# A transformer layer on eight cores: the denominator broadcast of every second head moves to the upper half of the array's columns

### What is the reference?

```python
def attn(x, Wqkv, bqkv, Wo, bo, gamma, beta):
    q, k, v = split_heads(x @ Wqkv + bqkv)          # 16 heads of 64
    q, k = rope(q), rope(k)
    w = softmax(q @ k.T / sqrt(64))
    h = x + (merge_heads(w @ v) @ Wo + bo)
    return layernorm(h) * gamma + beta

def ffn(x, w1, b1, w2, b2):
    return gelu(x @ w1 + b1) @ w2 + b2              # exact gelu

x = x + attn(layernorm(x), ...)
x = x + ffn(layernorm(x), ...)
```

### What was edited?

The broadcast of an odd head (r = 1, 3) writes partitions 64 to 127 of its bank, with a tile position at column 64 of the array. The copy of that head's values goes to partitions 64 to 127 of `scr_un`, which now has 128 partitions, and the product reads both operands there. Its destination is unchanged: the odd heads' rows of `attn_fm` were partitions 64 to 127 before.

```diff
-        nc.sbuf_tensor("scr_un", [64, 1024], F32, side="right") as scr_un,
+        nc.sbuf_tensor("scr_un", [128, 1024], F32, side="right") as scr_un,
...
         def bc_mm(tensor, r):
+            if r % 2 == 0:
+                return tensor.matmul(
+                    pwv[r][0:64, 0:512], ones_f[0:1, 0:64],
+                    den_sb[0:1, r * 512:r * 512 + 512],
+                    start=True, stop=True)
             return tensor.matmul(
-                pwv[r][0:64, 0:512], ones_f[0:1, 0:64],
+                pwv[r][64:128, 0:512], ones_f[0:1, 0:64],
                 den_sb[0:1, r * 512:r * 512 + 512],
-                start=True, stop=True)
+                start=True, stop=True, tile_position=(0, 64))
...
                     sb.inc("ev3", vector.tensor_copy(
-                        scr_un[0:64, 512:1024], pwv[r0 + 1][0:64, 0:512]))
+                        scr_un[64:128, 512:1024], pwv[r0 + 1][0:64, 0:512]))
...
+                        rows = slice(0, 64) if j == 0 else slice(64, 128)
                         last = vector.tensor_tensor(
-                            dst, scr_un[0:64, j * 512:(j + 1) * 512],
-                            pwv[r][0:64, 0:512], ALU.mult)
+                            dst, scr_un[rows, j * 512:(j + 1) * 512],
+                            pwv[r][rows, 0:512], ALU.mult)
```

### Where does the old version spend its time?

How to read it: one execution, slowest core, us unless ns; L and a number is a source line. 1 busy time by engine, 2 the same in 40 slices (tenths; PEclk the granted TensorE clock), 3 DMA queues, 4 the chain that set the end, 5 groups by cost and what they waited for, 6 DMA issues and landing times. The chain is left out here.

```text
span 2964.2 us, 30809 instructions; the slowest of 8 cores (2955.0 to 2964.2 us)
## 1 busy us (share of the span) xinstructions
PE 2136.1 (72%) x10338; PEld 756.6 (26%) x10338; DVE 622.1 (21%) x853; ACT 1448.8 (49%) x1718; POOL 381.4 (13%) x567
## 2 busy tenths in 40 slices
PE   1245476888888788888898888888543325999998
PEld 1112132332222222222222222222111102443443
DVE  4535597320000000000000000000045540001001
ACT  5611121018777687777877778777522222021120
POOL 1200000003333333331000000000022230000000
PEclk9988798989888898888988889888766667999999
DMA  6622421232222222221000000000112236243331
GB/s 203 192 85 75 128 85 57 72 81 78 82 81 80 93 81 81 75 82 52 1 1 1 1 15 1 1 1 1 64 54 77 79 101 219 89 142 103 110 114 43
DMA packets 124405, 220.72 MB, mean 74 GB/s; under 512 B 59232, under 2 KB 83936, under 8 KB 118880
## 3 DMA queue, kind: packets, MB, share of 16 engines
q0 software_dynamic: 30496, 121.66, 12.4%
q1 hardware_dynamic: 93760, 97.10, 11.3%
HBM read 166.29 MB, written 52.43 MB: 74 GB/s over the span
## 5 line engine op out<-in xcount | busy, mean ns | idle before, releaser
L653 PE MATMUL psc<-q_qc,k_fm 32*128 32x512 bf16 x4096 | 617.1, 407 | 191.2 <-ACT ring L756 95.5
L756 ACT ACTIVATE ring<-psc,negB_t 128x1024 bf16<-128x1024 f32 x512 | 570.5, 1114 | 330.7 <-PE psc L653 327.2
L760 ACT ACTIVATE ring<-psc,negB_t 128x1024 bf16<-128x1024 f32 x512 | 566.8, 1107 | 0.3
L707 PE MATMUL pwvA<-ring,v_tm 128*65 128x512 bf16 x1792 | 497.6, 402 | 9.7 <-DVE attn_fm L786 9.7
L653 PEld LDWEIGHTS psc<-q_qc,k_fm 32*128 32x128 bf16 x4096 | 131.8, 93 | 650.1 <-issue 650.0
L774 DVE COPY scr_un<-pwvA 64x512 f32<-64x512 f32 x32 | 21.8, 682 | 1101.8 <-PE pwvA L721 1100.1
L707 PEld LDWEIGHTS pwvA<-ring,v_tm 128*65 128x65 bf16 x1792 | 168.5, 114 | 317.0 <-issue 230.2
L1166 ACT ACTIVATE h<-pfA,b_pt_s 128x512 bf16<-128x512 f32 x64 | 44.0, 687 | 258.0 <-PE pfA L1134 257.9
L1150 PE MATMUL pfC<-w2bf,h 128*128 128x512 bf16 x512 | 157.2, 390 | 16.2 <-DVE scr L1103 16.2
L417 PE MATMUL psE<-lnbuf,wqk_bf 128*128 128x512 bf16 x384 | 99.0, 404 | 96.2 <-DMA lnbuf<-ln_s 57.6
L1150 PE MATMUL pfD<-w2bf,h 128*128 128x512 bf16 x512 | 156.8, 389 | 0.0
(11 more groups left out here) (132 smaller groups left out, 1899.8 us busy)
## 6 DMA issues: line engine op xcount, KB each, us to landing
wcf<-w POOLq DMA_DIRECT2D x128, 256.0 KB, 2.9
w1bf<-w1b_s POOLq DMA_DIRECT2D x32, 1024.0 KB, 4.9
xt<-x SPq DMA_DIRECT2D x48, 512.0 KB, 4.2
wstg<-wqkv POOLq DMA_DIRECT2D x24, 512.0 KB, 5.8
lnbuf<-ln_s SPq DMA_DIRECT2D x12, 1024.0 KB, 7.7
ln_s<-stg POOLq DMA_DIRECT2D x32, 256.0 KB, 4.7
lnvb<-ln_s SPq DMA_DIRECT2D x32, 256.0 KB, 3.3
w2b_s<-wcb POOLq DMA_DIRECT2D x64, 128.0 KB, 2.0
```

The lines of the kernel that those rows point to most:

```text
L653: return tensor.matmul(psc[:, r * 512:(r + 1) * 512], k_fm[rr, ch * S + kc * 128:ch * S + kc * 128 + 128], q_qc[rr, ch * 512:(ch + 1) * 51 ...
L707: wlast = tensor.matmul(pwv[r][0:VW, 0:512], v_tm[:, kcw * 16 * VW + h * VW: kcw * 16 * VW + h * VW + VW], ring[:, slot + r * 512:slot + ( ...
L756: sb.inc("e3a", scalar.activation(ring[:, slot:slot + 1024], psc[:, 0:1024], AF.Exp, bias=negB_t[:, :], scale=0.125))
L760: sb.inc("e3b", scalar.activation(ring[:, slot + 1024:slot + 2048], psc[:, 1024:2048], AF.Exp, bias=negB_t[:, :], scale=0.125))
```

### What were the times without the change?

| | before |
|---|---|
| time, median of 2 runs | 3052.31 us (3031.89 to 3072.72) |
| the profiled execution's own time | 2966.2 us |
| span of the profile, slowest core (6) | 2964.2 us |
| spans of the 8 cores | 2955.0 to 2964.2 us |
| TensorE busy | 2136.1 us, 72% |
| ScalarE busy | 1448.8 us, 49% |
| VectorE busy | 622.1 us, 21% |
| broadcasts (L660) on TensorE | 128 matmuls, 116.9 us busy, 1066 ns mean |
| VectorE products (L786) | 64, 43.5 us busy, 680 ns mean |

### What was predicted before the run?

TensorE was taken to bound the kernel where the change acts. Gains of 27 us with overlap or zero without were rounded between to 15 us, VectorE at zero, giving 3037 us, range 2980 to 3070 us.

### Did it help?

Run time went down by 1.6%.

The changed kernel took 2919.91 us (median of 11 runs, 2912.25 to 2985.32), the kernel before 2966.22 us (median of 10 runs, 2962.76 to 3072.72). The ratio is 0.9836, with a 95% interval from 0.9824 to 0.9847: 1.6% faster, or 48.6 us of 2966. In some executions of either kernel the cores of one die have a lower granted clock and the time is some per cent longer; medians and ranges count them, ratios leave them out.

What follows compares the result with a forecast made beforehand.

Steps and rivals of the forecast that it cites:

- Step 1: Boundary after a head group's 32 key steps: nearly all engines stop during broadcasts, copies and products; ScalarE idles 10.11 us.
- Step 2: Broadcast pair at a boundary: tiles sharing row 0 but differing in columns overlap, chance about one half; otherwise zero gain.
- Step 3: Broadcast pair at a boundary: three slots instead of four, saving 0.85 us a pair, 27 us (0.9%) over 32 pairs.
- The comparison in the same sentence: Key steps: eight score matmuls take 1.04 us, four value matmuls on all rows 0.98 us; read as roughly five slots.
- Step 4: VectorE at the boundary: same copies and products of 64 partitions by 512 elements, so priced at zero.
- The opposite way that was named: Broadcast pairs: layout changes drain one slot each, 2 x 0.85 us a pair, 54 us, making 3106 us; over 2% slower: 0.04.

### Why was the prediction wrong?

**The forecast** was a gain of 15 us, about half way between no overlap (0) and an overlap of one slot in four (27 us), and from it a time of 3037 us, in a range of 2980 to 3070 us. A slot is the distance from the start of one matmul to the next start on the same columns, 0.85 us for a broadcast. The kernel became 48.6 us faster by the ratio of the runs (0.9836, 0.9824 to 0.9847), more than three times as much, and took 2919.91 us.

**Main cause of the outcome.** Two broadcasts that share a row of the array and differ in columns run side by side in full, so a pair of them takes two slots where it took four. A pair is four matmuls, two for each head. In the changed kernel those of the two heads start within 0.04 us of each other, twice, and the time from the first start of a pair to VectorE's product falls from 3.75 to 2.1 us. Over 32 pairs that is 120.7 to 67.5 us, 53.2 us less; the attention stage became 50.8 us shorter. With all broadcasts placed in the upper columns, so that a pair shares its columns again, the time was that of the kernel before (ratio 0.9993, 0.9975 to 1.0011). With the new places kept and a wait between the two broadcasts, a pair took over 4.1 us and attention was 59.7 us longer than with the overlap. The new place alone brought nothing; two places that run at once brought the whole gain.

**Step 1, where it acts: right.** The boundary between head groups was taken to be a chain in which every wait counts, of TensorE's broadcasts and VectorE's copies and products, with ScalarE idle. The saving in the pairs did arrive: ScalarE's waits for scores fell from 327.2 to 275.0 us.

**Step 2, whether tiles in different columns overlap: left open at one half.** A tile is the part of the array that a matmul uses. No row of the kernel before has two tiles that share their rows and differ in columns, so the trace could not decide it. It was the right thing to be unsure of, but a forecast between two outcomes matches neither. The Trainium skill, page "TensorEngine Tiling (Array Packing)", section "Key Properties", says that different tiles can load weights and multiply in parallel, and its section "Tile-to-Partition Mapping" lists tiles that differ in columns alone. This case's trace agrees: in one pair the even head's first matmul starts at 743.32 us and the odd head's at 743.33.

**Step 3, the step that failed: three slots for a pair instead of four.** The saving of an overlap was sized at one slot, 0.85 us a pair, 27 us in all. It rested on the assumption that matmuls start in their order of issue (head 0 twice, then head 1 twice), so that only head 0's second could run beside head 1's first. The measured saving is 1.66 us a pair, nearly two slots (2 x 0.85 = 1.70): head 1's first matmul does not wait behind head 0's second. The assumption was drawn from the score matmuls, two for each of four heads, whose tiles differ in their rows: eight begin, and the next group begins 1.04 us later, which was read as five slots. The comparison in the same sentence did not give five. Four value matmuls on all rows took 0.99 us (the prediction writes 0.98 for the stretch from 1689.31 to 1690.30), which is 0.25 us each, and 1.04 us is 4.2 of these. It was also a reading of a merged line. Taken apart by narrow windows, the same stretch of the kernel before shows how many score matmuls ran at each moment (windows on TensorE for the line of the score matmuls, core 6: busy time, number of matmuls, clock, DMA):

```profile
1688.27:1688.29 0.02, 0.02 (x2) 1.00 0.00 0
1688.50:1688.52 0.02, 0.02 (x4) 1.00 0.00 0
1688.77:1688.79 0.02, 0.02 (x4) 1.00 0.00 0
1688.99:1689.02 0.03, 0.03 (x4) 1.00 0.00 0
```

Two start at 1688.27; at 1688.50 two more have joined, the first two still draining; then two at 1688.77 and two at 1688.99. That is four starts of two, 0.22 to 0.27 us apart: four slots for eight. The fourth slot and the change to the value matmuls together take 0.32 us, from 1688.99 to 1689.31, about 0.1 us more than a slot. It is plainer behind a boundary, where ScalarE stands idle and TensorE waits for none of its work between the eight (windows for the same line, core 6, weight loads shown too):

```profile
752.52:752.55 0.03, 0.03 (x4) 0.03 (x7) 0.50 0.00 0
752.55:752.85 0.30, 0.30 (x4) 0.11 (x8) 0.50 0.00 0
752.93:752.95 0.02, 0.02 (x8) 0.00 (x0) 0.50 0.00 0
```

The second number in brackets counts weight loads. Four score matmuls start at 752.52 and none until 752.85; by 752.95 the other four have joined: two slots for eight matmuls of four tiles, where starts in the order of issue would have taken five. So the kernel before already held the evidence that two matmuls to a tile, issued one behind the other, pair up with the next tile's. With the kernel before changed only so that the scores of two heads are issued alternately, the group took 1.03 us and TensorE's busy time on them was 616.4 us against 617.1 us, so the order of issue does not matter to them. Read that way, the sum would have been 32 x 1.70 = 54 us for an overlap.

The Trainium skill, page "TensorE: Matmul & The Clock Gate", section "The mechanism", says under "What overlaps and what doesn't" that matmuls start and end in strict program order. By that rule the pair would have three slots. The trace disagrees: in the program the even head's broadcast stands ahead of the odd head's as a whole, and the starts are even, odd (743.32, 743.33), even, odd (744.20, 744.24). Whether the engine takes them out of order or they reach it in another order than the program's isn't visible in the trace, and no run issued the broadcasts in another order.

**Step 4, VectorE at zero: right but for about 2 us.** Its copies and products are as many and as large as before, and were priced at nothing. A product takes 685 ns on average, against 680. The two copies of a pair start 0.70 us apart on average where it was 0.61. The boundaries, first broadcast to last product, became 51.3 us shorter and the pairs within them 53.2 us, which leaves about 2 us lost.

**The clock gave nothing extra.** A boundary has a granted clock of 0.50 (the lower level, 1.2 GHz) before and after. By the clock records of the two traces, attention spends 402.2 us at the lower level before and 351.5 us after (medians of the cores): the 50.7 us that are gone are as long as the whole gain of the stage, 50.8 us, so the time at the upper level did not change. When head 1 alone was moved, half the pairs brought 29 us (24 to 35), about half of the gain, so the effect adds up pair by pair.

**The opposite way that was named**, a drain of a slot whenever the array's layout changes between two broadcasts (54 us slower), did not show: the second head's broadcast starts 0.01 us behind the first one's.

**The level of the forecast, 3037 us, was set wrongly too, and it makes up most of the miss in the time.** It was set from a median of two runs (3052.31 us) although the profiled execution had taken 2966.2 us. All ten times of the kernel before have a median of 2966.22 us, and the two known ones are the highest and the third highest of them: 86 of the 117 us between 3037 and 2919.91. With the right level and the forecast gain of 15 us the number would have been 2951 us, still 31 us above the measured median, and these come from the gain.

### What carries over to other kernels?

Small matmuls that wait for nothing but one another and use at most half of the array's columns can be given different columns, even where they read the same row: two float32 broadcasts of 64 columns took the time of one. It pays where they stand in a chain on which all engines wait (here 32 times 1.66 us), and it asks that the consumer read its operands at the other partitions. Before sizing an overlap from a merged line of a timeline, take the line apart start by start: the distance to the next group also holds the change from one kind of matmul to the next, here some 0.1 us on top of the last slot. And compare like with like: four value matmuls took 0.99 us with the same change behind them, and eight score matmuls 1.04 us.

### What did the runs show of the hardware?

A second weight load and a second matmul on the same row of the array but other columns start while the first matmul runs: in the changed kernel both at 743.33 us, beside a matmul from 743.32. The Trainium skill, page "TensorE: Matmul & The Clock Gate", section "The mechanism", says that a weight load overlaps a running matmul only where the row group differs. This case's traces differ: the load at 743.33 us has the row shared and the columns apart, and in the kernel before, where all broadcasts use one place, a load starts at 749.83 us, at the start of a matmul there that takes 1.06 us.

VectorE's two copies out of PSUM start 0.61 us apart where both write the same partitions, and 0.70 us apart (0.69 to 0.70) where the second writes the other half. Timeline of the kernel before, and then of the one with all broadcasts in the upper columns, whose copies both write partitions 64 to 127:

```profile
747.53 0.68 DVE L774 COPY scr_un<-pwvA 64x512 f32<-64x512 f32 x1
748.14 0.67 DVE L776 COPY scr_un<-pwvA 64x512 f32<-64x512 f32 x1
```

```profile
839.73 0.68 DVE L774 COPY scr_un<-pwvA 64x512 f32<-64x512 f32 x1
840.34 0.68 DVE L776 COPY scr_un<-pwvA 64x512 f32<-64x512 f32 x1
```

In the changed kernel they are at 741.80 and 742.49. With head 1 alone moved, the first two copies of a boundary start 0.70 us apart and the last two, which write the same partitions, 0.61. Of the two copy pairs of a boundary one lies in the chain, so this costs 16 x 0.09 = 1.4 us of the about 2 us that were lost again. Why the copies no longer overlap was not tested.

A wait of TensorE for the end of its own matmul, put between the two broadcasts of a pair, cost 0.35 us a pair over the kernel before, where the same four matmuls run one behind the other without it (131.9 against 120.7 us over 32 pairs).
